# Cross-attention on eight cores: each early weight chunk loaded in two transfers instead of one

## The edit

A row of a chunk is cut where the weights end. The weights (columns 0 to 640) and the context or inputs (the rest) become two transfers into the same places as before, and both count on the semaphore of the slot. Each wait therefore asks for twice the count, and still for both parts. The contexts of the first three chunks are issued by ScalarE, ahead of its first activation, on its own queue; SyncE issues the other 23 transfers.

```diff
+ACT_LOADS = 3
@@ load_chunk, on SyncE
                     width = C + (TOK if which == "wk" else S)
-                    sp.dma_start(raw[:, n % RAW_SLOTS, 0:width], {"wk": kc, "wq": qx}[which][k, :, 0:width])\
-                      .then_inc(w_loaded[n % RAW_SLOTS], DMA)
+                    for part in (slice(0, C), slice(C, width))[:1 if n < ACT_LOADS else 2]:
+                        sp.dma_start(raw[:, n % RAW_SLOTS, part], {"wk": kc, "wq": qx}[which][k, :, part])\
+                          .then_inc(w_loaded[n % RAW_SLOTS], DMA)
@@ context_high, on ScalarE; the waits of weight_high and x_high_part change alike
-                    act.wait_ge(w_loaded[k % RAW_SLOTS], DMA * (k // RAW_SLOTS + 1))
+                    act.wait_ge(w_loaded[k % RAW_SLOTS], 2 * DMA * (k // RAW_SLOTS + 1))
@@ ScalarE, ahead of its first chunk
+                for k in range(ACT_LOADS):
+                    act.dma_start(raw[:, k, C:C + TOK], kc[k, :, C:C + TOK]).then_inc(w_loaded[k], DMA)
                 for k in range(KC):
                     context_high(k)
                     weight_high(k)
```

More of the change, by code:

```diff
@@ L411, in weight_high @@
                     else:
-                        act.wait_ge(w_loaded[n % RAW_SLOTS], DMA * (n // RAW_SLOTS + 1))
+                        act.wait_ge(w_loaded[n % RAW_SLOTS], 2 * DMA * (n // RAW_SLOTS + 1))
                     if which == "wk" and k >= SPLIT_SLOTS:
@@ L434, in x_high_part @@
                     if b == 0:
-                        act.wait_ge(w_loaded[(WQ + c) % RAW_SLOTS], DMA * ((WQ + c) // RAW_SLOTS + 1))
+                        act.wait_ge(w_loaded[(WQ + c) % RAW_SLOTS], 2 * DMA * ((WQ + c) // RAW_SLOTS + 1))
                     elif b == 1:
```

## The program it belongs to

```python
# x (32, 512, 640), ctx (32, 77, 1024), 20 heads of 32
q = heads(x @ to_q_w)
k = heads(ctx @ to_k_w)
v = heads(ctx @ to_v_w)
s = einsum('bhqd,bhkd->bhqk', q, k) * 32 ** -0.5
out = merge(einsum('bhqk,bhkd->bhqd', softmax(s), v))
return out @ to_out_w + to_out_b + x
```

## Baseline

| | before |
|---|---|
| median of 3 runs | 254.08 us (253.36 to 254.1) |
| the profiled execution | 254.36 us |
| its span on the slowest core | 252.6 us |
| TensorE (PE) busy | 244.8 us, 97% |
| weight load (PEld) busy | 186.9 us, 74% |
| ScalarE (ACT) busy | 157.0 us, 62% |
| VectorE (DVE) busy | 153.6 us, 61% |
| GpSimd (POOL) busy | 96.1 us, 38% |
| mean granted TensorE clock, slowest core | 0.879 |

### Its profile

How to read it: one execution, slowest core, us unless ns; L and a number is a source line. 1 busy time by engine, 2 the same in 40 slices (tenths; PEclk the granted TensorE clock), 3 DMA queues, 4 the chain that set the end, 5 groups by cost and what they waited for, 6 DMA issues and landing times.

```text
span 252.6 us, 4932 instructions; the slowest of 8 cores (251.1 to 252.6 us)
## 1 busy us (share of the span) xinstructions
PE 244.8 (97%) x1646; PEld 186.9 (74%) x1646; DVE 153.6 (61%) x332; ACT 157.0 (62%) x748; POOL 96.1 (38%) x143
## 2 busy tenths in 40 slices
PE   7999999999999999989999999999999999999984
PEld 2999789987869666666867768676786777668653
DVE  1684624566787595582957747565477567677315
ACT  3575858679868686665847658364585587467200
POOL 2000069345655241534426355161552453363200
PEclk9988888888888888888888888888999999999999
DMA  6999970563519757265464644535276365456325
GB/s 157 313 323 310 370 237 1 126 140 81 144 26 266 194 154 241 53 210 164 134 190 139 168 135 151 142 116 127 83 175 159 107 189 125 131 153 176 116 94 208
DMA packets 17721, 41.24 MB, mean 163 GB/s; under 512 B 2592, under 2 KB 3360, under 8 KB 17696
## 3 DMA queue, kind: packets, MB, share of 16 engines
q1 hardware_dynamic: 13952, 29.52, 41.7%
q0 software_dynamic: 3232, 10.49, 13.8%
q10 hardware_dynamic: 512, 0.92, 1.1%
HBM read 18.96 MB, written 5.24 MB: 96 GB/s over the span
## 4 chain that ended last, share of the span: by engine, by line
PE 80%; DMA 10%; DVE 5%; ACT 3%; issue 1%; SPq 1%; ACTq 0%
PE bank L690 28%; PE bank L734 25%; PE bank L706 9%; PE bank L721 9%; PE bank L659 8%; DMA chunks_raw<-qx 4%; DMA chunks_raw<-kc 4%; DMA probs_t<-turned 2%; DVE x_raw L573 1%; ACT probs L456 1%; DVE neg_max L537 1%; ACT wq_split L415 1%; DVE x_split L532 1%; SPq L308 1%; ACT x_split L442 0%
## 5 line engine op out<-in xcount | busy, mean ns | idle before, releaser
L456 ACT ACTIVATE probs<-bank,neg_max 128x77 f32<-128x77 f32 x320 | 99.5, 356 | 24.0 <-DVE neg_max L537 24.0
L370 POOL TENSOR_TENSOR probs<-probs,rsum 128x308 f32<-128x308 f32 x80 | 60.4, 755 | 109.7 <-DVE rsum L543 109.3
L690 PE MATMUL bank<-x_split,wq_split 128*128 128x512 f32 x300 | 82.6, 432 | 2.0 <-DVE x_split L532 1.9
L456 ACT ACTIVATION_READ_ACCUMULATOR probs<-bank,neg_max 128x1 f32 x320 | 75.6, 236 | 0.0
L690 PEld LDWEIGHTS bank<-x_split,wq_split 128*128 128x128 f32 x300 | 62.0, 213 | 18.1 <-DVE x_split L532 2.6
L734 PE MATMUL bank<-o_t,wo_split 128*128 128x512 f32 x300 | 75.2, 407 | 0.0
L551 DVE STREAM_TRANSPOSE turned<-probs 128x384 f32<-128x384 f32 x80 | 55.4, 697 | 27.4 <-POOL probs L370 27.4
L734 PEld LDWEIGHTS bank<-o_t,wo_split 128*128 128x128 f32 x300 | 59.1, 199 | 14.1 <-issue 1.7
L537 DVE TENSOR_REDUCE neg_max<-bank 128x4 f32<-128x308 f32 x80 | 32.7, 472 | 33.3 <-PE bank L706 33.3
L472 ACT ACTIVATE o_t<-bank 128x512 fp32r<-128x512 f32 x20 | 12.0, 609 | 41.4 <-PE bank L721 41.4
L706 PEld LDWEIGHTS bank<-keys,queries 32*128 32x128 f32 x640 | 22.1, 207 | 15.9 <-issue 14.6
(11 more groups left out here) (33 smaller groups left out, 119.7 us busy)
## 6 DMA issues: line engine op xcount, KB each, us to landing
probs_t<-turned SPq DMA_DIRECT2D x78, 192.0 KB, 3.3
tile_out<-x POOLq DMA_DIRECT2D x15, 256.0 KB, 3.4
out<-tile_out POOLq DMA_DIRECT2D x15, 256.0 KB, 2.4
chunks_raw<-kc SPq DMA_DIRECT2D x8, 474.0 KB, 8.2
chunks_raw<-qx SPq DMA_DIRECT2D x5, 576.0 KB, 9.7
x_raw<-x POOLq DMA_DIRECT2D x10, 256.0 KB, 3.4
wo_raw<-wo SPq DMA_DIRECT2D x5, 320.0 KB, 4.1
v_raw_a<-wva SPq DMA_DIRECT2D x4, 384.0 KB, 10.8
```

Of the source, the lines that this page charges most:

```text
L370: nc.gpsimd.tensor_tensor(tiles_of(h), tiles_of(h), rsum[:, n % 2, h, :].unsqueeze(2).to_broadcast([P, QT, N_TXT]), ALU.mult).then_inc(pro ...
L456: last = nc.scalar.activation(tiles_of(h)[:, t, :], bank(h)[:, t * N_TXT:(t + 1) * N_TXT], ACT.Exp, bias=neg_max[:, n % 2, h, t:t + 1], ac ...
L690: last = nc.tensor.matmul(bank_of("Q", n), wq_s[:, w, c, g * P:(g + 1) * P], x_s[:, b % 2, a, c, :], start=c == 0 and i == 0, stop=c == CC ...
```

## Forecast, written ahead of the run

The prediction took the load-bound first 30 us, two long DMA pieces ahead of TensorE, to bound the kernel. Packets at +0.9 us less 0.4 us for an earlier first chunk gave +0.5 us: 254.5 us, range 252.7 to 256.4.

## Measured

The edit hardly moved the run time (+0.18%).

| | before | after |
|---|---|---|
| median, timed together | 253.83 us (lowest 253.28) | 254.32 us (lowest 253.75) |
| ratio | | 1.0018, 95% interval 1.0010 to 1.0026 |
| the profiled execution | 254.36 us | 253.91 us |
| its span, slowest core | 252.6 us | 252.1 us |

The kernel became 0.18% slower: a small difference, but clear of the noise, since the interval of the ratio does not hold 1. The ratio is taken from the undisturbed executions alone, so it makes the difference 0.46 us where the two medians lie 0.49 us apart. The profiled executions alone would say the opposite, 253.91 against 254.36 us. In the execution after only two cores had the mean granted clock that all eight had before, and the slowest of two is likely to be faster than the slowest of eight (core, span, mean granted clock).

A forecast was written before the change was run, and what follows sets the result against it.

The forecast's parts named there:

- That the load stage passes its delay on to the end: First 30 us, the load-bound stretch: its end moves the kernel's end; a later query chunk costs nearly its whole delay.
- The number of packets: Loads of the 8 key chunks: 1,024 more, smaller packets, if one row is one packet.
- Their price: Chunk loads: estimated 44 ns per packet whatever its size, at most 2.8 us; a third counted, +0.9 us.
- The earlier first chunk through ScalarE: Start of the loads: ScalarE's parallel issue should bring the first chunk some 0.4 us earlier.
- The sum: Whole kernel: packets +0.9 us and the earlier first chunk 0.4 us give +0.5 us, forecast 254.5 us.
- The way to the other side: Loads: two queues fill engines sooner, packets cost nothing, query chunks land 1.3 us earlier, 252.8 us; faster given 0.27.
- what SyncE's further issues cost by themselves: SyncE's queue in the loads: ten more issues at 0.65 us each, mostly hidden behind a deep queue.

## Afterwards

### Why the prediction was right on the time, and where its steps missed

The main cause: the cut turns each of the 1,664 rows of the early chunks from one packet into two, for the same bytes, in the one stage in which the kernel waits for its loads. The chunks come later, and TensorE's first query products, on which everything behind depends, end later. Shown by a kernel that had only the packets (each row in two pieces, still one transfer per chunk): its median core span, the median over the cores that were granted nearly the full clock, rose by 1.2 us, that of the change by 1.05 us, on the same chip. With four pieces per row it rose by 4.75 us on another. Where the change was first timed it cost 0.46 us by the ratio of 1.0018 (medians 254.32 and 253.83 us).

How a further packet costs its time is open. Where the change was first timed, a longer time in the transfer engines is enough: the chunks' packets took 22.66 us of each engine's time where they had taken 22.11 us, and the last of them landed 0.36 us later. On the later chip it isn't: with two pieces per row they took 23.09 instead of 22.97 us, 0.1 us more, but the last of them landed 1.1 us later, at 27.75 instead of 26.61 us. The engines were less busy at the start there, 0.55 of the first 5 us against 0.69, and half of the 284 KB that were late at 27 us were late at 5 us. Why, was not isolated.

**That the load stage passes its delay on to the end: right.** The forecast was that a later query chunk costs nearly its whole delay at the end of the kernel. In all eight cores of the trace before, the span ends 221.5 to 222.1 us after ScalarE's copy of the first finished queries begins, though that copy begins anywhere from 29.34 to 30.80 us. Beside the kernel before on a later chip, the change's last chunk landed 0.98 us later on average, the copy began 0.94 us later, and the median core span rose by 1.05 us.

**The number of packets: wrong.** The forecast counted 1,024 more and left the 4,608 byte rows of the query chunks as they were. Each of them had been a single packet too, and 208 semaphore writes came on top: 17,721 packets became 19,593. A look at the packet counts by size in the trace before would have shown it.

**Their price: near, by a rough discount.** The forecast drew a line through two kinds of traffic, got 44 ns per packet and counted a third of it, 15 ns. The four-piece kernel paid 4.75 x 16 / 4992 = 15 ns per packet at full granted clock. Undisturbed packets show only 8 to 10 ns (148 ns for a whole row of 3,792 bytes, 102 + 54 ns for its two parts), and on the later chip most of the delay wasn't in the length of the packets at all. So the 15 ns are a price per packet in kernel time; the forecast's picture, a fixed time per packet in a busy engine, is shown for a part of it at most. By the right count, 15 ns would have given 1664 x 15 / 16 = 1.6 us, more than the change cost anywhere.

**The earlier first chunk through ScalarE: wrong.** The forecast took 0.4 us off because ScalarE issues three of the transfers beside SyncE. The first context was split at 4.89 us on average after and at 4.74 us before, and on another chip at 5.30 us after and 4.84 us before. With all parts issued by SyncE the median core span came out only 0.25 us above the change, within the scatter, so ScalarE's issues are worth at most that. With only the first three chunks cut and their contexts on ScalarE the median core span was 0.45 us above the kernel before, with a ratio whose interval holds no difference. Nor did more data come at the start: 841 KB per core in the first 5 us before, 744 KB with the change, and 742 KB with the same parts all on SyncE. The Trainium skill, "DMA: Bandwidth & Descriptors", section "Rules for kernel authors", says that spreading transfers over issuing engines doesn't add bandwidth, as all run on the same 16 engines, and saves issue time alone; these runs agree.

**The sum: near by luck.** +0.9 and -0.4 gave +0.5 us, and +0.46 us was measured. The missing packets would have raised the sum, and so would dropping the gain at the start, to 1.6 us. On the later chip the change cost 1.05 us, twice the sum. Why it cost only 0.46 us where it was first timed isn't settled. The traces, one execution of each kernel, show that the loads lost less there: the last chunk landed 0.36 us later and the copy of the first finished queries began 0.29 us later, against 0.98 and 0.94 us on the later chip. One candidate is slack. At the lower granted clock TensorE is busy with the key products without a gap until about 26 us, so that a late chunk waits in its slot for nothing: in one trace of the change, from 16 to 27 us, a core at clock 0.81 was busy 11.00 of 11 us and a core at 1.00 only 10.51. The other is that chips differ: by 27 us the kernel before had received 7,588 KB per core where the change was first timed and 7,392 KB on the chip of the later runs. Cores with a clock near 0.88 on the later chips lost about as much as those at full clock or more: 0.9 us with the change (two cores against six), and with all parts on SyncE 1.4 us on one chip (two against 32) and 4 us on the other (four against six). On so few cores this speaks for the chip rather than for the clock, and doesn't settle it.

**The way to the other side: did not happen.** The forecast's strongest rival was that two queues fill the engines sooner, for 252.8 us. They did not. Where the change was first timed, 781 KB per core had come by 5 us instead of 861 KB, and by 27 us 139 KB less than before, 0.43 us at the 325 GB/s moved from 16 to 27 us.

Not isolated: what SyncE's further issues cost by themselves, which the forecast took as mostly hidden. The kernel meant for it, each chunk in two transfers of 64 whole rows, rose by 6.7 us in the median core span while its packets became slow, 247 instead of 148 ns. That the packets alone reach the cost of the whole change leaves the issues little room.

### What to carry to other kernels

In a stage that waits for its loads, count packets and not only bytes: rows that lie together in HBM and are waited for together are cheapest as one packet per row, here even at 3,792 and 4,608 bytes. A cut pays only where something can start on the first part, and here every wait asked for both parts. Before a forecast for such a stage, read the packet counts by size in the trace, and ask which engine has slack at the clock that the slowest core will have.

### What the runs showed of the hardware that was not expected

- A transfer to 64 partitions moves its rows more slowly: the 3,792 byte packets took 247 ns in the median instead of 148 ns, and the 4,608 byte ones 311 instead of 178 ns, and each core received 234 GB/s on average from 5 to 16 us, where the kernel before had 277 on the other chip. The cause was not isolated.
- The same kernel had cores at a mean granted clock of 0.879 with spans of 252 us, and cores at 1.0 with 235 us, side by side in one execution. That is 7%, about forty times the effect of the change. The share of cores at the lower clock differed by chip (near 0.88 it was 32 of 184 cores of the kernel before on one, 6 of 280 on another), and small effects could be read only from cores of equal clock.
- More packets for the same rows showed before the transfer engines were full. On the last chip, after 5 us, 841 KB per core had come with whole rows, 742 to 744 KB with each row cut in two transfers, on one queue or on two, and 697 KB with each row in two pieces of one transfer, and the engines were less busy (0.69 of the time against 0.62 with the change, 0.58 with all parts on one queue and 0.55 with two pieces).
